# Token stage of a small vision tower: halves one at a time on TensorE, encoding added straight behind, loads and warm-up reordered

### What does this kernel compute?

```python
def noisy_linear(x, w, b, sw, sb, eps_in, eps_out):
    ei, eo = f_noise(eps_in), f_noise(eps_out)      # sign(v) * sqrt(|v|)
    return x @ (w + sw * (eo[:, None] * ei[None, :])).T + b + sb * eo
x = unfold_patches(inputs)                          # (16, 64, 256)
g = noisy_linear(x, W1...)
x_gate = g * tanh(softplus(g))
x = x_gate * noisy_linear(x, W2...)
h = x @ W3.T + W3_b + position_encoding
n = layernorm(h)
q, k, v = einsum('bsx,xAnh->Abnsh', n, qkv)         # 8 heads of 64
emb = einsum('sf,fnh->nsh', sins, positional)       # relative positions
h = h + attention(q + q_bias, k, v, emb) @ out_w + out_b
h = h + experts_top2(layernorm(h))                  # 8 experts, all computed
h = h + self_attention(layernorm(h))
h = h + expert_choice(layernorm(h))
```

### What was edited?

The small weights are loaded ahead of the query weights. TensorE does sixteen warm-up products in place of ten; it then does gate and inner layer of half 0, then of half 1. The encoding's products follow at once and the relative-position product goes behind the third layer; the three filling products between are dropped, and ten later ones become six. VectorE does the inner product of a half right behind its gate. Of the norm of half 1, the last tile is applied behind the low part of half 0's turned tokens; before, that low part stood behind all of them and behind the copy of the relative positions.

```diff
+            sp.dma_start(sml[:], small).then_inc(S["in_small"], 16)
             sp.dma_start(qw[:], qkv_w).then_inc(S["in_qkv"], 16)
-            sp.dma_start(sml[:], small).then_inc(S["in_small"], 16)
...
-            keep_busy(10, 7)
-
-            for layer, full in ((0, "gate_full"), (1, "inner_full")):
-                pe.wait_ge(S["noisy_w"], layer + 1)
-                for c in range(2):
-                    pe.wait_ge(S["in_x0"] if c == 0 else S["in_x1"], 16)
+            keep_busy(16, 7)
+
+            for c in range(2):
+                pe.wait_ge(S["in_x0"] if c == 0 else S["in_x1"], 16)
+                for layer, full in ((0, "gate_full"), (1, "inner_full")):
+                    pe.wait_ge(S["noisy_w"], layer + 1)
                     for kt in range(KT):
                         last = mm(bank[2 * c + layer][:], wn[:, layer, kt], x_in[:, c, kt], start=kt == 0, stop=kt == KT - 1)
                     last.then_inc(S[full], 1)
 
-            pe.wait_ge(S["in_pos"], 16)
             pe.wait_ge(S["in_consts"], 16)
-            for np_ in range(NP):
-                last = mm(bank[4][:, np_ * L:(np_ + 1) * L], pw[0:FREQS, np_ * P:(np_ + 1) * P],
-                          cst[0:FREQS, SINS:SINS + L], start=True, stop=True)
-            last.then_inc(S["emb_full"], 1)
-            keep_busy(3, 7)
-
             pe.wait_ge(S["pe_bias"], 1)
             for c in range(2):
                 for t in range(TH):
...
                 last.then_inc(S["embed_full"], 1)
+
+            pe.wait_ge(S["in_pos"], 16)
+            for np_ in range(NP):
+                last = mm(bank[4][:, np_ * L:(np_ + 1) * L], pw[0:FREQS, np_ * P:(np_ + 1) * P],
+                          cst[0:FREQS, SINS:SINS + L], start=True, stop=True)
+            last.then_inc(S["emb_full"], 1)
...
-            keep_busy(10, 7)
+            keep_busy(6, 7)
             turn(0, 0, 7, xn)
...
-            dve.wait_ge(S["noisy_b"], 2)
-            for c in range(2):
+                dve.wait_ge(S["noisy_b"], 2)
                 gated_inner(c)
...
-            def norm_apply(k, c, src):
+            def norm_apply(k, c, src, some=slice(0, TH)):
...
-                for t in range(c * TH, (c + 1) * TH):
+                for t in range(c * TH, (c + 1) * TH)[some]:
...
-            for c in range(2):
-                dve.wait_ge(S["h_ready"], c + 1)
-                norm_apply(0, c, lambda t: bank[5 + t // TH][:, t % TH * X:(t % TH + 1) * X])
+            def embedded(t):
+                return bank[5 + t // TH][:, t % TH * X:(t % TH + 1) * X]
+
+            dve.wait_ge(S["h_ready"], 1)
+            norm_apply(0, 0, embedded)
+            dve.wait_ge(S["h_ready"], 2)
+            norm_apply(0, 1, embedded, slice(0, 3))
+            turned_lo(0, 7, slice(0, HALF))
+            norm_apply(0, 1, embedded, slice(3, TH))
             dve.wait_ge(S["gate_sum"], 2)
             dve.wait_ge(S["emb_full"], 1)
             dve.tensor_copy(k_emb[:, :, B], bank[4][:, 0:NP * L].rearrange("p (n v) -> p n v", n=NP)).then_inc(S["emb_ready"], 1)
...
-            turned_lo(0, 7, slice(0, HALF))
             for np_ in range(NP):
                 dve.wait_ge(S["qkv_full"], NP + np_ + 1)
```

### Where does the old version spend its time?

The page is one execution under the profiler, slowest core; times in us unless marked ns, Lnnn a source line. Parts: engine busy times, 40 slices in busy tenths (PEclk is TensorE's granted clock), DMA queues, the critical chain, the costliest instruction groups (busy, mean ns, idle before and its releaser), DMA issues.

```text
span 231.4 us, 4344 instructions
## 1 busy us (share of the span) xinstructions
PE 211.2 (91%) x1533; PEld 159.8 (69%) x1533; DVE 160.9 (70%) x373; ACT 134.0 (58%) x235; POOL 79.5 (34%) x75
## 2 busy tenths in 40 slices
PE   7599899998757999899999999999999889889993
PEld 2257577766656887688888888888887465469973
DVE  4574573588897598978787878787885676594323
ACT  5283456887567556676767676767693242445520
POOL 0004982024246100053526262626244643470000
PEclk9999999999999999999999999999999999999999
DMA  6999405957670000423232414120200000000003
GB/s 175 296 355 303 172 0 112 195 107 148 132 225 0 3 0 3 110 79 80 101 99 86 104 78 107 74 93 0 91 3 0 3 1 0 0 0 3 0 0 91
DMA packets 28065, 19.83 MB, mean 86 GB/s; under 512 B 23696, under 2 KB 25040, under 8 KB 27920
## 3 DMA queue, kind: packets, MB, share of 16 engines
q1 hardware_dynamic: 28048, 19.61, 30.2%
HBM read 15.90 MB, written 3.70 MB: 85 GB/s over the span
## 4 chain that ended last, share of the span: by engine, by line
PE 71%; DVE 14%; DMA 5%; POOL 3%; ACT 2%; issue 2%; SPq 1%; DVEq 0%; ACTq 0%
PE banks L585 17%; PE banks L587 16%; PE banks L586 16%; DMA x_in<-x_cols 3%; PE banks L935 3%; PE banks L696 3%; PE banks L609 2%; DMA rel_sb<-rel_dram 2%; PE banks L593 2%; POOL rstd L282 2%; PE banks L957 2%; DVE xn L1055 1%; PE banks L599 1%; PE banks L747 1%; DVE onehot L1303 1%
## 5 line engine op out<-in xcount | busy, mean ns | idle before, releaser
L478 ACT ACTIVATE banks<-banks,b 128x512 f32<-128x512 f32 x64 | 40.5, 663 | 20.1 <-PE banks L587 17.8
L1152 DVE TENSOR_TENSOR hid_lo<-banks,hid_hi 128x512 fp32r<-128x512 f32 x64 | 40.9, 680 | 0.0
L308 POOL TENSOR_TENSOR w_lo<-raw,w_hi 128x1024 fp32r<-128x1024 f32 x8 | 19.2, 2406 | 42.2 <-ACT w_hi L489 41.6
L1161 DVE CAST hid_hi<-banks 128x512 fp32r<-128x512 f32 x32 | 21.9, 685 | 16.2 <-ACT banks L478 16.2
L585 PE MATMUL banks<-xt_hi,w_hi 128*128 128x512 f32 x64 | 25.9, 404 | 1.0 <-DVE hid_lo L1152 0.9
L599 PE MATMUL banks<-idle 128*128 128x512 bf16 x94 | 25.0, 406 | 1.2 <-DVE idle L992 1.2
L326 POOL TENSOR_TENSOR acc<-acc,scaled 128x512 f32<-128x512 f32 x15 | 19.4, 1290 | 18.3 <-DVE scaled L1207 18.1
L587 PE MATMUL banks<-xt_hi,w_lo 128*128 128x512 f32 x64 | 25.2, 394 | 0.0
L587 PE MATMUL banks<-hid_hi,w_lo 128*128 128x512 f32 x64 | 25.2, 394 | 0.0
L586 PE MATMUL banks<-hid_lo,w_hi 128*128 128x512 f32 x64 | 25.2, 394 | 0.0
L586 PE MATMUL banks<-xt_lo,w_hi 128*128 128x512 f32 x64 | 25.2, 394 | 0.0
(11 more groups left out here) (198 smaller groups left out, 427.1 us busy)
## 6 DMA issues: line engine op xcount, KB each, us to landing
raw<-moe SPq DMA_DIRECT2D x8, 512.0 KB, 4.8
comb_bc<-comb_dram SPq DMA_DIRECT2D x8, 512.0 KB, 4.3
m<-moe SPq DMA_DIRECT2D x1, 2060.0 KB, 8.9
rel_dram<-pos_sb SPq DMA_DIRECT2D x8, 256.0 KB, 3.1
rel_sb<-rel_dram SPq DMA_DIRECT2D x16, 128.0 KB, 3.4
x_in<-x_cols SPq DMA_DIRECT2D x2, 512.0 KB, 6.2
rel_dram<-pads SPq DMA_DIRECT2D x4, 256.0 KB, 7.2
qw<-qkv_w SPq DMA_DIRECT2D x1, 768.0 KB, 9.1
```

The costliest lines, as they stand in the source:

```text
L308: pool.tensor_tensor(w_lo[j][:], raw[j][:], w_hi[j][:].bitcast(F32), ALU.subtract)\
L478: act.activation(bank[ft][:], bank[ft][:], ACT.Silu, bias=b1[j][:, ft:ft + 1]).then_inc(S["silu"], 1)
L1152: dve.tensor_tensor(hid_lo[:, c, ft], bank[ft][:], hid_hi[:, c, ft].bitcast(F32), ALU.subtract)\
L1161: dve.tensor_copy(hid_hi[:, c, 2 * pair + 1], bank[2 * pair + 1][:]).then_inc(S["h_hi"], 1)
```

### How fast was the old version?

| what | before |
|---|---|
| median of 3 runs | 233.57 us |
| the profiled execution, own time | 233.91 us |
| its span | 231.4 us |
| TensorE / VectorE / ScalarE / GpSimd busy | 91% / 70% / 58% / 34% |
| share of the chain that ended last: TensorE / VectorE / DMA | 71% / 14% / 5% |
| sigmoids' table load on ScalarE, start | 14.02 us |
| VectorE: inner product of half 1; product with the sigmoids, start | 15.70 us; 16.36 us |
| VectorE: norm of half 0 applied, start | 22.80 us |
| first product of the projection, start | 26.48 us |

### What was predicted before the run?

TensorE's order up to the projection was taken to hold the end. About 1.5 us from earlier embedding plus about 0.6 us from the low part made 2.1 us; 233.57 - 2.1 is 231.5 us, range 229.8 to 233.2.

### What happened to the run time?

Faster: a run takes 0.89% less time than it did.

The kernel after takes 231.29 us (median of 17 runs, 230.78 to 233.3) against 234.28 us for the kernel before (17 runs, 231.68 to 236.41). The ratio is 0.9911, with a 95% interval from 0.989 to 0.9933: faster, by 0.9%, or about 2.1 us. That ratio is over the fast runs alone and is not the ratio of the two medians, 0.987, which are over all 17. The profiled execution took 230.78 us, its span is 228.9 us, against 231.4 us of span before.

What follows compares the result with a forecast made beforehand.

Steps and rivals of the forecast that it cites:

- TensorE's order bound the stage: Up to the projection: twelve of sixteen product records, 5.42 us, stand after half 1 lands, then 1.03 + 0.75 + 1.78 us.
- all that is gained by the first projection reaches the end: Behind the first projection: TensorE mostly continuous, other engines shift along, so nearly all of about 2.1 us reaches the end.
- the third layer would then wait for the gate: Third layer: encoding ends near 16 us, not 19.1; gate 1 about 0.5 us later, first mixed half near 17.2 us.
- GpSimd's low part of the query weights: Before the reciprocal root: 1.27 us job behind ScalarE's copy holds the root, cutting the 1.9 us gain to about 1.5.
- the earlier low part of the turned tokens gives 0.6 us: Before the first projection: low part ahead of one norm tile and the positions copy, start 25.74 us to near 23.6.
- half 0's inner layer ahead of half 1: Token products: inner 0 runs before half 1 lands, ending near 10.7 us; half 1 ends near 14.1 instead of 15.6 us.
- the six added warm-up products: TensorE's start: about 0.25 us each, as the three fillers took, ending near 7.1 us; gate 0 follows.
- The fear that they take 0.43 us each: Rival at warm-up: gate 0 held until 8.15 us, attention swallows the rest, 234.0 us; slower by over 1% 0.06.
- the sum of 2.1 us: At the first projection: about 1.5 us left from the embedding plus about 0.6 us from the low part's move.

### Why was the prediction right?

A span "at full clock" is one of an execution whose mean granted clock was 0.997 or more; "the layer order" is the old one, gate layer for both halves and then inner layer for both.

The prediction said 231.5 us, within 229.8 to 233.2, most likely within 1% of the kernel before, with 0.38 for faster by more than that. The kernel took 231.29 us with a ratio of 0.9911.

The main cause of the measured gain is that less of TensorE's work stands ahead of the third layer. Two moves do that: eight records of relative-position products (1.03 us) and three fillers (0.75 us) no longer stand between TensorE's last token product and the encoding (the encoding's move), and half 0's inner layer runs before half 1 is taken up (the halves' order). With both undone and everything else of the change kept, the third layer started 8.82 us behind the taking up of half 1, as in the kernel before (8.83 us), and the ratio was 0.9982 (0.9947 to 1.0017). The encoding's move done alone in the kernel before brought the first projection 1.74 us nearer to the taking up of half 1 and the time to a ratio of 0.993 (0.9896 to 0.9964), against 0.9911 (0.989 to 0.9933) for the whole change. With the encoding's move undone and the halves' order kept it was 0.9913 (0.9877 to 0.995). So one of the two moves is enough for nearly all of the gain.

- That TensorE's order bound the stage, and that all that is gained by the first projection reaches the end: right. The projection began 2.36 us earlier and the rest of the span was 204.8 us after and 204.9 us before.
- That the third layer would then wait for the gate, near 17.2 us: right. It started at 17.07 us behind 1.16 us of waiting for VectorE's product with the sigmoid. Half 1's gate activation started 0.25 us later than before (12.44 against 12.19 us), not 0.5 us. In the three kernels with halves and encoding both moved it starts 4.63 us behind half 1's gate activation, in each.
- That GpSimd's low part of the query weights, held by ScalarE's copy, would take about 0.4 us of it: mis-sized, it took about nothing. The low part ended at 18.17 + 1.26 = 19.43 us and the moments of half 0 at 19.40 us, so the reciprocal root, started at 19.49 us, lost 0.03 us. The prediction let the two jobs collide without timing the moments, 1.17 us from their first statistics (18.23 to 19.40 us).
- That the earlier low part of the turned tokens gives 0.6 us: right, and a little too large. The wait of 0.55 us became 0.03 us, and the way from the third layer to the first projection 7.05 us instead of 7.48 us; with the old place put back it was 0.55 us of waiting and 7.55 us again. The times of that kernel, ratio 0.9903, don't resolve it.
- That half 0's inner layer ahead of half 1 is one of the gains: the step that failed as an explanation. The row did end at 14.0 us instead of 15.6 us, as predicted, but it was slack. With the layer order put back and all else kept, the ratio was 0.9863 (0.9818 to 0.9909) and the median span at full clock 228.4 us, 0.8 us shorter than with the whole change. Without the encoding's move the halves' order does help: 229.3 us with it, 230.3 us with both undone. The two moves open the same slack, the gate closes it, and the halves' order alone puts four more records ahead of the gate product that is now critical. In the traces half 1's gate activation starts at 12.07 to 12.82 us with that order and sixteen products, and at 11.61 and 11.94 us in the two kernels with sixteen and the layer order.
- What the prediction left out of that step is that the landing of half 1, from which its row was counted, is a draw. The load was issued at 2.59 us each time and landed between 8.7 us (whole change) and 10.1 us (kernel before) in the eight traces. With the layer order and the encoding moved, the third layer started 7.04 us behind the taking up of half 1 in both kernels measured (16.95 - 9.91 and 16.73 - 9.69 us). With the halves' order it follows the end of the warm-up instead, at 9.81 us in the whole change (17.07 - 7.26 us), and an early landing gives nothing. An estimate: with the layer order and the whole change's own landing, TensorE's row would have reached the third layer at 7.26 us and 6.87 us of token products (their time in the trace of the kernel with the encoding's move undone) and 1.78 us of encoding, that is at 15.9 us, 1.2 us sooner; in the trace with the layer order, where half 1 landed at 9.87 us, it was 0.1 us. The 0.8 us lies between. It stays argued: no trace of one of the shorter executions was taken, the whole change was not run again beside that kernel, and the two ratio intervals just overlap.
- That the six added warm-up products run at about 0.25 us and end near 7.1 us: near. They ended at 7.26 us in the profiled execution, and between 6.66 and 7.63 us in the four other kernels with sixteen. The fear that they take 0.43 us each and end at 8.15 us came true in none of the five traces. But the other side of it was missed: with ten instead of sixteen, six of ten full-clock executions were 1.1 to 2.1 us longer than the other four. The one trace, of a long execution, shows the first products at half rate, 0.85 us a record, and half 1's gate activation at 13.75 us, 1.31 us later than with sixteen.
- The gain of the trace, 2.5 us of span, is larger than that of the spans at full clock, 1.6 to 1.75 us. The profiled execution of the kernel before took half 1 up at 10.17 us, while three others in the layer order took it up at 9.59, 9.69 and 9.91 us. Part of the 1.6 us that TensorE's row seemed to gain was a late load in the one trace that the sum was worked out from. So the sum of 2.1 us was 0.3 us short of the profiled pair's 2.36 us and 0.35 to 0.5 us above what the spans at full clock show.

What stays open: the share of the new order of the loads, small weights ahead of query weights. The bias and the encoding were ready at 12.00 us (11.38 + 0.62 us) with it and at 14.63 us with the old order in the kernel with the encoding's move alone, and TensorE could use them at 13.96 and 14.94 us; it was not run by itself. In the whole change the old order would have made the encoding late by some 0.7 us, and behind the encoding stand 1.16 us of waiting, so by these rows it should matter little; that is argued, not shown. Half 1 landed at 8.7 to 9.9 us in the six traces with the new load order and at 9.6 and 10.1 us in the two with the old one, too few to say whether the order moves it. But with both moves undone, new loads and warm-up kept, the spans at full clock were 0.5 to 0.65 us shorter than those of the kernel before, about what the low part's new place gives, which leaves little for the loads. The later fillers, ten cut to six, weren't run by themselves either: with ten of them the high part of the turned tokens started 1.91 us behind the first norm tile (22.50 - 20.59 us, the kernel before with the encoding's move alone), with six 1.79 us (22.37 - 20.58 us, the change with the low part back in its old place), so they are worth about 0.1 us at most.

### What carries over to other kernels?

When work is taken off one engine's row ahead of a join, find the second chain into the join first: two moves that shorten the same row are worth the distance to that chain once, not twice. Once the other chain holds the join, look for what stands ahead of its own first producer; that four more products there cost 0.8 us here is likely by the spans, not shown by a trace. And read a single trace's load times as one draw: work sums from the landing, not from the start of the span, and ask what an order does when the load comes early.

### What did the runs show of the hardware?

TensorE's rate in the first 10 us isn't a matter of the instruction order alone. After the same ten warm-up products, 1.18 to 5.63 us, and a gap of about 0.8 to 0.9 us, two executions ran the same records 0.85 us and 0.43 us apart. Sixteen warm-up products ended anywhere from 6.66 to 7.63 us in the five traces, the same instructions each time: their weight loads were 0.43 us apart up to 4.57 us in the execution that ended first, and up to 6.70 us in the one that ended last. The profile's column of the granted clock doesn't show the slow rate: it reads 1.00 in these two windows of the kernel with ten (window, its length, busy us and count of the token products and of their weight loads, granted clock, DMA share, GB/s), with three and four records in 2.00 and 1.90 us:

```profile
6.50:8.50 2.00, 1.97 (x3) 0.94 (x4) 1.00 1.00 358
8.50:10.40 1.90, 1.90 (x4) 0.78 (x3) 1.00 1.05 268
```

The two rates are a factor of two apart, as the levels of 1.2 and 2.4 GHz are. The Trainium skill, in "TensorE: Matmul & The Clock Gate", section "Part 1: The HAM clock gate (the "warmup" mystery)", says that the engine starts at 1.2 GHz and reaches 2.4 GHz after sustained activity, and that the point is run-variable, the same kernel showing different counts of slow products. The traces agree, with warm-up ends spread over 1 us. In the spans there are two groups, their middles about 1.6 us apart, with ten warm-up products, and one group 0.8 us wide with sixteen.

The lower clock late in the run was also unexpected: a granted clock of 0.68 over 195 to 200 us in one execution, whose way from the first projection to the end was about 0.8 us longer than in the other traces, in a stretch that the change doesn't touch. With the change 6 of 17 executions had a mean clock below 0.997, of the kernel before 17 of 27 in the first group of experiments and 9 of 23 in the second. That may be why the medians of all runs (231.29 and 234.28 us) lie 3.0 us apart and the spans at full clock only 1.6 to 1.75 us; it was not tested.
